# Three PSUM banks for each attention score stream, one shared by the projections, one for the product

**Trace summary.** One profiled execution on the slowest core, in us unless ns is written; L12 is line 12 of the kernel. 1 busy time (PEld: TensorE's weight loads), 2 busy tenths in 40 slices (PEclk: granted clock), 3 DMA queues, 4 the chain that ended last, 5 costly groups with the idle time before them and its releaser, 6 DMA issues.

```text
span 2875.2 us, 56585 instructions; the slowest of 8 cores (2862.4 to 2875.2 us)
## 1 busy us (share of the span) xinstructions
PE 2589.5 (90%) x16578; PEld 1302.0 (45%) x16578; DVE 1816.4 (63%) x3292; ACT 1277.5 (44%) x2154; POOL 591.6 (21%) x1044
## 2 busy tenths in 40 slices
PE   3888888888888888888599999999999999999997
PEld 1354454455445555554244444444444444444443
DVE  5787888787277877877265555555555555555552
ACT  2588888888468888888311111111121111211110
POOL 4433333332245555553000000000000000000000
PEclk9899999999989999999799999999999999999999
DMA  9455464548044444446522222322223322232221
GB/s 245 111 149 146 114 162 127 151 112 172 10 136 132 133 131 129 131 119 190 168 56 63 52 59 52 70 63 52 60 51 70 62 52 60 51 71 62 52 50 50
DMA packets 395810, 282.22 MB, mean 98 GB/s; under 512 B 312064, under 2 KB 353152, under 8 KB 394624
## 3 DMA queue, kind: packets, MB, share of 16 engines
q1 hardware_dynamic: 395520, 278.60, 38.8%
HBM read 175.78 MB, written 44.04 MB: 76 GB/s over the span
## 4 chain that ended last, share of the span: by engine, by line
PE 50%; DMA 1%; DVE 0%; issue 0%; ACT 0%; DVEq 0%; SPq 0%; ACTq 0%
PE psD L1246 15%; PE psG L1228 15%; PE psU L1228 15%; PE psO L1205 4%; DMA gqT<-gupq 0%; DMA xqT<-xq 0%; DMA aT<-a_scr 0%; DVE h L1313 0%; DVE xq L1324 0%; DVE fst L1283 0%; DVE osb L1374 0%; ACT L1257 0%; DVE x L1279 0%; DVE gup L1334 0%; DVE mx L1337 0%
## 5 line engine op out<-in xcount | busy, mean ns | idle before, releaser
L896 DVE TENSOR_REDUCE nmx<-S 128x1 f32<-128x512 f32 (+3 forms) x1280 | 751.4, 607 | 183.8 <-PE S L789 103.3
L990 ACT ACTIVATE PT<-S 128x512 bf16<-128x512 f32 (+3 forms) x1280 | 655.8, 531 | 196.1 <-PE S L805 90.1
L1269 ACT ACTIVATE gates<-psG,fg 128x1024 f32<-128x1024 f32 x128 | 142.6, 1114 | 1038.0 <-PE psG L1228 1037.6
L789 PE MATMUL S<-KT,QT 96*128 96x512 bf16 (+3 forms) x1280 | 453.7, 356 | 78.3 <-DVE nmx L896 63.7
L805 PE MATMUL S<-QT,KT 128*128 128x512 bf16 (+3 forms) x1280 | 446.4, 349 | 83.5 <-ACT PT L990 78.1
L1228 PE MATMUL psG<-w8g,xqT 128*128 128x512 fp8e4 x2048 | 465.8, 381 | 15.0 <-DMA xqT<-xq 15.0
L1228 PE MATMUL psU<-w8u,xqT 128*128 128x512 fp8e4 x2048 | 462.9, 379 | 0.0
L1246 PE MATMUL psD<-w8d,gqT 128*128 128x512 fp8e4 x2048 | 448.6, 380 | 12.8 <-DMA gqT<-gupq 12.8
L1334 DVE TENSOR_TENSOR gup<-psU,gates 128x1024 f32<-128x1024 f32 x128 | 156.7, 1225 | 429.6 <-PE psU L1228 429.6
L208 PE MATMUL S<-w8g,w8u 128*128 128x512 bf16 x1024 | 374.1, 381 | 6.1 <-DVE qtmp L223 5.9
L841 PEld LDWEIGHTS S<-V,PT 128*128 128x128 bf16 x4352 | 284.9, 97 | 191.2 <-issue 5.8
(11 more groups left out here) (101 smaller groups left out, 2408.2 us busy)
## 6 DMA issues: line engine op xcount, KB each, us to landing
wr<-wgT SPq DMA_DIRECT2D x64, 512.0 KB, 5.9
wr<-wuT SPq DMA_DIRECT2D x64, 512.0 KB, 4.6
wr<-wdT SPq DMA_DIRECT2D x64, 512.0 KB, 4.8
w8u<-wqp SPq DMA_DIRECT2D x16, 1024.0 KB, 8.8
fx<-x SPq DMA_DIRECT2D x32, 512.0 KB, 5.2
out<-osb SPq DMA_DIRECT2D x32, 512.0 KB, 5.6
w_scr<-w8o SPq DMA_DIRECT2D x96, 128.0 KB, 1.7
xb<-x SPq DMA_DIRECT2D x16, 512.0 KB, 6.0
```

The lines of the kernel that those rows point to most:

```text
L789: mm = tensor.matmul(out=bank(n % 2, w), lhsT=QT[P % 2][hd][0:96, 128 * i:128 * i + 128], rhs=KT[P % 2][hd][0:96, 512 * c:512 * c + w], st ...
L896: vector.tensor_reduce(out=nmx[U % 2][:, a:a + 1], in_=bank(n % 2, w), axis=AX.X, op=ALU.max, negate=True).then_inc(m_max, 1)
L990: scalar.activation(out=pt(p, Q, hd, j, off), in_=bank(2 + n % 2, 512, off), func=AF.Exp).then_inc(e_exp, 1)
L1269: scalar.activation(out=gates[u % 2][:], in_=psG[:], func=AF.Silu, scale=fg[:, t:t + 1]).then_inc(f_gate, 1)
```

**Timings so far.**

| what | value |
|---|---|
| median of 3 runs (lowest to highest) | 3051.35 us (2879.03 to 3180.38) |
| profiled execution, own time | 2876.73 us |
| its span, slowest core | 2875.2 us |
| spans of the 8 cores | 2862.4 to 2875.2 us |
| mean granted TensorE clock of the 8 cores | 0.981 to 0.985 |
| busy: TensorE, VectorE, ScalarE, GpSimd | 2589.5, 1816.4, 1277.5, 591.6 us |

**Computes.**

```python
h = layernorm(x)
q = concat(h @ Wq, rope(h @ Wqr))            # 16 heads, 64 + 32
latent = h @ Wkvd                            # 256
k = concat(latent @ Wku, rope(h @ Wkr))      # rope part shared by the heads
v = latent @ Wvu
s = where(causal, q @ k.T / sqrt(96), -inf)
m = max(s, -1); e = exp(s - m)
attn = e / (sum(e, -1) + exp(lobo_log))
x = x + (attn @ v) @ Wo
h = layernorm(x)                             # then the FFN, inner 4096
x = x + bitlinear(silu(bitlinear(h, w_gate)) * bitlinear(h, w_up), w_down)
```

**Patch.** Row scores rotate over banks 0 to 2. Key scores and transposed maxima share a ring of slots in banks 3 to 5; the last two key tiles of a unit (256 and 128 columns) go into one slot and one exponential of 384. K and Q projections share bank 6, with their matmuls put at fixed steps of a cycle of 20. The products of both heads use bank 7, and those of j = 0, 1, 2 are issued 2, 1 and 1 steps later than before. The scaling of the next sequence's LayerNorm goes from VectorE (two halves) to GpSimd (one whole tile), with the negated means computed ahead on VectorE. The core of the diff:

```diff
-    NSTEP = NMAIN + LP + 3
...
+    def place(Q, j):
+
+        i = max(0, j - 4 * Q)
+        return ((0, 512, 0), (0, 384, 128), (0, 256, 256),
+                (256, 128, 384))[i]
+
+    maxima_at, keys_at, products_at, unit_done = {}, {}, {}, {}
+    slot_of_max, slot_of_key = {}, {}
+    for g in range(NMAIN):
+        p, n = divmod(g, 80)
+        if n in unit_end:
+            Q, hd = unit_end[n]
+            maxima_at[g + 1 + LT] = (p, Q, hd)
+        Q, hd, j = e_items[n]
+        if j < 4 * Q + 3:
+            keys_at[g + LE] = (p, Q, hd, j)
+        x = g + LP + (2, 1, 1)[j] if j < 3 else g + LP
+        products_at.setdefault(x, []).append((p, Q, hd, j))
+        if j == 4 * Q + 3:
+            unit_done[x] = (p, Q, hd)
+    NSTEP = max(products_at) + 4
+    for x in range(NSTEP):
+        if x in keys_at:
+            slot_of_key[keys_at[x]] = len(slot_of_max) + len(slot_of_key)
+        if x in maxima_at:
+            slot_of_max[maxima_at[x]] = len(slot_of_max) + len(slot_of_key)
+    NSLOT = len(slot_of_max) + len(slot_of_key)
+    q_steps = {5: (0, (0,)), 6: (0, (1,)), 7: (0, (2,)), 8: (0, (3,)),
+               9: (0, (4,)), 10: (0, (5,)), 11: (0, (6, 7)),
+               14: (1, (0,)), 15: (1, (1,)), 16: (1, (2,)), 17: (1, (3,)),
+               18: (1, (4, 5)), 19: (1, (6, 7))}
...
-                    need(tensor, m_max, n - 1)
+                    need(tensor, m_max, n - 2)
                     mm = tensor.matmul(
-                        out=bank(n % 2, w),
+                        out=bank(n % 3, w),
...
-                def key_scores(n, P, Q, hd, j):
-                    off = max(0, 128 * (j - 4 * Q))
+                def key_scores(p, Q, hd, j0):
+                    P, r = NPAIR * s + p, (NSLOT * s
+                                           + slot_of_key[(p, Q, hd, j0)])
+                    if j0 == 0:
+                        tensor.wait_ge(slot_free, NSLOT * s + 1
+                                       + slot_of_max[(p, Q, hd)])
+                    need(tensor, slot_free, r - 2)
+                    for j in range(j0, j0 + (2 if j0 == 4 * Q + 2 else 1)):
+                        c0, w, off = place(Q, j)
+                        mm = tensor.matmul(
+                            out=slot(r, c0, c0 + w),
+                            lhsT=KT[P % 2][hd][:, 128 * j:128 * j + 128],
+                            rhs=QT[P % 2][hd][:, 512 * Q + off:
+                                              512 * (Q + 1)],
+                            start=True, stop=(j < 4 * Q))
+                        if j >= 4 * Q:
+                            mm = tensor.matmul(
+                                out=slot(r, c0, c0 + 128),
+                                lhsT=c_mask[:], rhs=c_ident[:],
+                                start=False, stop=True)
+                    mm.then_inc(slot_full, 1)
...
+                def project(P, c, step):
+                    if step == 2:
+                        tensor.wait_ge(q_tm, 8 * P + 2 * c)
+                        for k in range(2):
+                            mm = k_matmul(tensor, bank(6), P % NPAIR, c, k)
+                        mm.then_inc(k_ps, 1)
+                    elif step in q_steps:
+                        hd, ks = q_steps[step]
+                        if ks[0] == 0:
+                            tensor.wait_ge(wq_bf, P + 1)
+                            if hd == 0:
+                                tensor.wait_ge(k_ev, 8 * P + 2 * c + 2)
+                            else:
+                                tensor.wait_ge(q_tm, 8 * P + 2 * c + 1)
+                        for k in ks:
+                            mm = q_matmul(tensor, bank(6), P, hd, c, k)
+                        if ks[-1] == 7:
+                            mm.then_inc(q_ps, 1)
...
+                def product(p, Q, hd, j):
+                    if j < 4 * Q + 3:
+                        tensor.wait_ge(slot_free, NSLOT * s + 1
+                                       + slot_of_key[(p, Q, hd, j)])
                     if j == 0:
-                        tensor.wait_ge(m_row, 8 * P + 2 * Q + hd + 1)
-                    need(tensor, e_exp, n - 1)
-                    mm = tensor.matmul(
-                        out=bank(2 + n % 2, 512, off),
-                        lhsT=KT[P % 2][hd][:, 128 * j:128 * j + 128],
-                        rhs=QT[P % 2][hd][:, 512 * Q + off:512 * (Q + 1)],
-                        start=True, stop=(j < 4 * Q))
-                    if j >= 4 * Q:
-                        mm = tensor.matmul(
-                            out=bank(2 + n % 2, off + 128, off),
-                            lhsT=c_mask[:], rhs=c_ident[:], start=False,
-                            stop=True)
-                    mm.then_inc(e_ps, 1)
-
-                def project(P, m, k, maxima):
-                    c, hd = divmod(m, 2)
-                    if m % 2 == 0 and k == 0:
-                        tensor.wait_ge(k_ev, 8 * P + m)
-                        need(tensor, m_row, maxima)
-                        for kk in range(2):
-                            mm = k_matmul(tensor, bank(4), P % NPAIR, c, kk)
-                        mm.then_inc(k_ps, 1)
-                    if k >= 2:
-                        if k == 2:
-                            tensor.wait_ge(wq_bf, P + 1)
-                            tensor.wait_ge(q_tm, 8 * P + m)
-                        mm = q_matmul(tensor, bank(5), P, hd, c, k - 2)
-                        if k == 9:
-                            mm.then_inc(q_ps, 1)
-
-
-
-                def product(n, p, Q, hd, j):
-                    tensor.wait_ge(e_exp, n + 1)
-                    if j == 0:
-                        need(tensor, o_sb,
-                             8 * (NPAIR * s + p) + 2 * Q + hd - 1)
+                        need(tensor, o_sb, 8 * (NPAIR * s + p) + 2 * Q + hd)
                     for t in range(max(0, j - 4 * Q), 4):
                         mm = tensor.matmul(
-                            out=S[:, 512 * (6 + hd) + 65 * t:
-                                  512 * (6 + hd) + 65 * t + 65],
-                            lhsT=pt(p, Q, hd, j, 128 * t, 128 * t + 128),
+                            out=S[:, 3584 + 65 * t:3584 + 65 * t + 65],
+                            lhsT=pt(p, Q, hd, j, t),
...
+                def transposed_maxima(p, Q, hd):
+                    U = 8 * (NPAIR * s + p) + 2 * Q + hd
+                    r = NSLOT * s + slot_of_max[(p, Q, hd)]
                     tensor.wait_ge(m_split, U + 1)
-                    need(tensor, m_row, U)
-                    tensor.wait_ge(k_ev, keys)
+                    need(tensor, slot_free, r - 2)
                     for t in range(4):
                         mm = tensor.matmul(
-                            out=S[:, 2048 + 128 * t:2176 + 128 * t],
+                            out=slot(r, 128 * t, 128 * t + 128),
                             lhsT=msp[U % 2][:, 128 * t:128 * t + 128],
                             rhs=c_ident[:], start=True, stop=True)
-                    mm.then_inc(m_tp, 1)
-
-                keys, maxima = 8 * (NPAIR * s + 1), 8 * NPAIR * s
+                    mm.then_inc(slot_full, 1)
...
-                def next_hidden(i, f):
-                    if i % 4 == 0 and f == 0:
-                        vector.wait_ge(n_std, i // 4 + 1)
-                        vown.count(vector.reciprocal(rs[:], sd[:]))
-                        vown.settle(vector)
-                    need(vector, n_out[i % 2], 16 * (i // 2))
-                    half = slice(512 * f, 512 * (f + 1))
-                    inst = vector.tensor_scalar(
-                        out=hb[i % 2][:, half], in0=xb[i % 4][:, half],
-                        scalar1=mv[:, 2 * (i % 4):2 * (i % 4) + 1],
-                        scalar2=rs[:, i % 4:i % 4 + 1], op0=ALU.subtract,
-                        op1=ALU.mult)
-                    if f == 0:
-                        vown.count(inst)
-                    else:
-                        inst.then_inc(n_h, 1)
...
+                    if x in unit_done:
+                        normalize(*unit_done[x])
...
+                def exponential(p, Q, hd, j):
+                    n = 80 * p + e_pos[(Q, hd, j)]
+                    r = NSLOT * s + slot_of_key[(p, Q, hd, j)]
+                    w = 384 if j == 4 * Q + 2 else place(Q, j)[1]
+                    a = 512 * (n % NPT)
+                    if n >= NPT:
+                        scalar.wait_ge(p_done, NMAIN * s + n - NPT + 1)
+                    scalar.wait_ge(slot_full, r + 1)
                     scalar.activation(
-                        out=pt(p, Q, hd, j, off),
-                        in_=bank(2 + n % 2, 512, off),
-                        func=AF.Exp).then_inc(e_exp, 1)
+                        out=PT[:, a:a + w], in_=slot(r, 0, w),
+                        func=AF.Exp).then_inc(slot_free, 1)
...
+                        scalar.wait_ge(k_ps, 4 * P + c + 1)
+                        for hd in range(2):
```

(167 more changed lines are left out.)

2 lines of the change are left out of this document (1 added, 1 removed).

**Predicted.** The prediction took the attention stages as bound by coupling through two-bank score streams, with no engine full. Its terms, 2877 - 95 - 10 + 20 = 2792 us, gave a forecast of 2790 us, between 2710 and 2855.

**Outcome.** Change in run time: -4.1%.

The changed kernel took 2766.86 us in its profiled execution (before: 2876.73 us). The ratio of the times is 0.9587, with a 95% interval of 0.9501 to 0.9674: 4.1% faster.

A forecast was written before the change was run, and what follows sets the result against it.

The forecast's parts named there:

- main term: Attention stages: a third bank per score stream removes about two thirds of 141.8 us of TensorE stops, some 95 us.
- The merged key tiles: Last two key tiles of each attention unit as one activation: 21 us less ScalarE work, perhaps 10 us showing.
- The LayerNorm scaling: Scaling moves from VectorE, not the busiest engine, to mostly idle GpSimd; no time was counted for it.
- The single product bank: Next attention unit's first product waits for VectorE's normalization of the last: 0.15 us a unit, 20 us lost.
- The strongest way to be slower: Product and shared projection banks stop TensorE 1.5 us a unit: 192 us paid, about 2964 us; slower by over 2% 0.06.

**Why the prediction was right, and which of its terms were not.**

The main cause of the outcome is the third bank of each score stream. With both streams back at two banks, and everything else of the change kept, the kernel took 1.0056 of the time before; with three each it takes 0.9587. The third banks won 4.7%, 135 us, and the rest of the change cost about 16 us of it, as measured beside two banks. Part of the 135 us repays the transposed maxima's move into the keys' banks; that part is not shown.

**What bounds the attention stages.** The prediction said that no engine is full there, and that TensorE, which issues two streams of scores in one order, stops whenever the reader of either stream still holds both its banks. The runs bear this out. A stretch of the kernel before, in order of time (start us, duration us, engine, line; in brackets the idle time ahead and what ended it; the lines of other engines and work are left out), shows one such stop:

```profile
407.93 0.22 PE L789 MATMUL S<-KT,QT 96*128 96x128 bf16 x1
...
408.11 0.68 DVE L896 TENSOR_REDUCE nmx<-S 128x1 f32<-128x512 f32 x1
...
408.90 0.17 DVE L901 TENSOR_REDUCE nm<-nmx 128x4 f32<-128x16 f32 x1
...
408.94 0.27 PE L789 MATMUL S<-KT,QT 96*128 96x256 bf16 x1
...
409.08 0.22 DVE L915 TENSOR_SCALAR den<-S,c 128x4 f32<-128x4 f32 x1
...
409.40 0.18 DVE L921 RECIPROCAL den<-den 128x4 f32<-128x4 f32 x1
...
409.54 0.28 PE L841 MATMUL S<-V,PT 128*128 128x65 bf16 x4
...
409.75 0.42 DVE L925 TENSOR_TENSOR oS<-S,den 128x256 bf16<-128x256 f32 x1 [0.17 <-DVE den L921]
...
410.10 0.28 DVE L896 TENSOR_REDUCE nmx<-S 128x1 f32<-128x128 f32 x1
...
410.52 0.32 PE L789 MATMUL S<-KT,QT 96*128 96x384 bf16 x1 [0.70 <-DVE nmx L896]
...
410.74 0.38 PE L805 MATMUL S<-QT,KT 128*128 128x512 bf16 x1
```

Between two maxima VectorE is away for 1.3 us (408.79 to 410.10 us) with the end of one unit and the normalization of another, while TensorE's row tiles start 1.01 us apart (407.93 and 408.94 us). Both of these tiles still wait for their maximum, so the row scores' banks are both full, TensorE idles 0.70 us, and the key scores, which had nothing to do with it, come late too. A third bank lets VectorE be a tile later: with three banks for both streams the longest stop behind the maxima is 0.6 us, where with two and all else kept it is 2.1 us. Behind the exponentials the longest stays 2.6 us, but the stops are 43 and not 130. The Trainium skill says of gaps that repeat on the engine that should be full (Perfetto Trace Analysis, Identifying Performance Opportunities) that they can mean that there isn't enough PSUM for the next tile. The trace agrees: TensorE's listed stops behind exponentials and maxima went from 141.8 us in the kernel before to 57.5 us with one bank more for each.

**The size of the main term.** The prediction took two thirds of the listed stops (TensorE's idle time that the trace puts down to exponentials and maxima), 95 us. The third banks won 135 us: this is the step that was mis-sized. From the kernel before to the changed one the listed stops fell by 84.3 us, about as foreseen. From the kernel with two banks for both streams to the one with three they fell from 174.2 to 63.4 us, the maxima's transposes counted in and the new stop for the normalization left out. What was overlooked is that idle time is only part of a stop. A matmul of 512 columns counts 379 ns of busy time, while such matmuls in a row start 0.21 us apart (187 in 40 us of the FFN). So ahead of a stop up to some 0.16 us in which no other matmul starts counts as busy, and a stop shorter than that is not listed at all. That reading is worked out from the rows and not tested by a run, but the busy time moves as it says. The same 16578 matmuls count 2602.7 us busy with two banks for both streams (page of that kernel, slowest core) and 2562.3 us with three, 40.4 us less, though the latter core's last matmuls ran at a lower clock:

```profile
PE 2602.7 (90%) x16578; PEld 1287.6 (44%) x16578; DVE 1803.7 (62%) x3264; ACT 1272.8 (44%) x2026; POOL 609.4 (21%) x1060
```

For core 2 of the kernels before and after, with a mean clock of 0.982 in both, the listed stops in the attention stages (those behind the projections' evictions and the normalization too) went from 163.6 to 86.2 us, 77.4 us less. The time up to just ahead of the FFN, before and then changed (columns: us; busy PE, PEld, DVE, ACT, POOL; clock; DMA; GB/s):

```profile
0.00:1410.00 1410.00, 1151.71 (x9938) 651.60 (x9938) 1037.51 (x2144) 1044.84 (x1932) 591.62 (x1044) 0.97 0.52 140
```
```profile
0.00:1290.00 1290.00, 1111.44 (x9938) 630.07 (x9938) 998.34 (x2126) 1003.27 (x1804) 610.64 (x1060) 0.97 0.54 154
```

The same 9938 matmuls count 40.3 us less busy. Together that is 117.7 us of the 124.9 us by which this core's span fell.

**The merged key tiles.** The prediction gave them 10 us. With the two tiles apart again the ratio was 0.9575, against 0.9587 with them merged: nothing that can be measured. ScalarE has 12.8 us less to do, where the prediction counted 21 us, but its mean load was not what bound the stage. That its lateness by bursts was, and that three banks mostly bridge it, fits the fewer stops but was not tested by itself; what merging is worth beside two banks was not measured.

**The LayerNorm scaling.** The prediction gave it no time, as VectorE was not the busiest engine. With it back on VectorE alone the ratio was 0.9585, and the FFN began 4.7 us later: right within about 5 us.

**The single product bank.** The prediction counted 0.15 us a unit, 20 us in all, for the wait of the next unit's first product on the normalization. The trace of the changed kernel lists this very wait at 22.2 us. The strongest way to be slower, 1.5 us a unit, did not come: 22.2 us over 128 units is 0.17 us. Whether those 22.2 us are a cost of their own is not shown. With two row banks the wait was 0.2 us, and a second product bank then changed nothing. The wait is borne out by the trace, the cost by no run.

**What the rest cost.** With two banks for both streams all other parts of the change are left, and they made the kernel 0.56% slower than before, 16 us (19.6 us by the start of the FFN). Neither the merging nor the LayerNorm move is behind that, as far as their effect beside three banks tells. Left are the shared projection bank with its new steps, the later products and the maxima in the key ring; these were not told apart. The listed stops behind the maxima were 90.1 us in that kernel and 63.7 us before, those behind the exponentials 66.6 and 78.1 us. Beside three banks this cost can be another.

So the sum -95 - 10 + 20 = -85 us should have been -135 + 0 + 16 = -119 us. The likeliest time of 2790 us was 23 us above the profiled 2766.86 us and 35 us above the fastest run, 2755.43 us. It was inside the range, with the direction and the mechanism right and the third banks' term too small by 40 us. The 10 us for the merged tiles, which did not show, made up for part of that, and this is luck. The 20 us for the product bank lie near the 16 us that the rest cost, but whether the product bank is any of them is not shown.

**What to carry to other kernels.**

Where one engine issues two streams in order and two others drain them, look at the longest absence of a reader between two of its tiles and not only at its mean load. If that absence is longer than a step, a third buffer for each stream can win where less work for the readers does not; here 4.7% against nothing measurable for 12.8 us of ScalarE's work and some 5 us at most for 17.4 us of VectorE's. Buffers of slower turnover (projections, products) can pay for it; here what that and the other moves cost came to 16 us. When pricing such a stop, add to the listed idle time a third to a half as much again for the part that is counted as busy (40 us of busy time beside 77 to 111 us of stops here), and test the buffers with everything else of the change kept, as the rest may cost time while the sum looks good.

**What the runs showed of the hardware.**

- Durations of activations in a row overlap. In the changed kernel 896 exponentials of 512 columns have a mean of 601 ns, 538 us in all, but 489.1 us busy. This can be why splitting 128 tiles of 384 columns into 256 and 128 added 12.8 us to ScalarE's busy time, where the mean durations of the kernel before (382 + 275 against 491 ns) make it 21 us.

```profile
L1019 ACT ACTIVATE PT<-S 128x512 bf16<-128x512 f32 x896 | 489.1, 601 | 90.4 <-PE S L843 63.0 <-PE S L850 17.8 <-PE S L882 2.7
```

- GpSimd scales a LayerNorm tile of 1024 columns in 1197 ns, where VectorE took two halves of 629 ns, 1258 ns, in the kernel before, and two of 544 ns, 1088 ns, when the scaling with the negated means was put back on it. The changed kernel:

```profile
L1095 POOL TENSOR_SCALAR nh<-nx,nmu,nrs 128x1024 bf16<-128x1024 f32 x16 | 19.2, 1197 | 9.1 <-DMA h_scr<-nh 6.5 <-POOL QT L239 2.6
```

  The Trainium skill states (GPSIMD Engine Reference, Engine selection) that elementwise work with two tensor inputs is about twice as slow there as on VectorE, but with one input runs at roughly line rate. The traces agree for this one-input scaling (1197 ns against 1088 and 1258 ns).

- The granted clock can differ between cores of one die. Near the end of the FFN cores 4 and 5 of the changed kernel were granted 0.90 and then 0.81 in windows of 40 us while TensorE was busy without a gap, and cores 6 and 7, on the same die, 1.00; early in the first attention stage it was cores 6 and 7 that had 0.81 (140 to 180 us) and core 4 that had 1.00. The late drop cost core 4, the slowest of the profiled execution, 15 us, a seventh of what the change won; the early one let cores 6 and 7 begin the FFN some 14 us after the mean of the others. So before a few microseconds of such a kernel are read, the clock of each core has to be looked at stage by stage.
